# Where a fused graph layer sums its 391 edge blocks: two beside each group of the first pass, three beside the lone first attention, five in every slot of the recurrent cell

## The chip, the core and the metric

The kernel is one program on one core of a Trainium2 chip. TensorE (PE) multiplies matrices, VectorE (DVE) and ScalarE (ACT) work elementwise, GpSimd (POOL) here does nearly nothing but issue indirect DMAs (gathers), and SyncE (SP) issues the plain DMAs. The metric is the device time of one execution in microseconds. The kernel before takes 4251.01 us, the median of three runs (4250.54 to 4254.87).

## The reference

```python
xn = _layernorm(x)                                   # 12500 x 256
msg = xn[src] + relvectors[edge_type]                # 200000 edges, sorted by dst
red = segment_sum(msg, dst)                          # rows summed by destination
x = x + gru_cell(red, xn) + mix(xn)                  # mix: linear attention, norm, 256-1024-256 MLP, norm
x = x + experts(_layernorm(x))                       # 8 experts of three 256x256 layers, softmax gate
```

The linear attention needs `sum over all nodes of phi(k)^T v` before the first query can be answered, so the mixer takes two passes over the nodes. The destinations are drawn as `12500 * u ** 2` and sorted: low nodes have many edges, high ones few.

## The kernel before

The nodes are padded to 25 groups of 4 tiles of 128 rows (512 rows a group). The program has five phases, one after the other: the normalisation of all rows, stored as pairs of 16-bit halves (`norm_phase`); a first pass of the mixer, which projects keys and values and accumulates their product (`mix_phase`, `group_a`); the first attention, of group 0, which stands alone because no group before it is there to be worked on beside it; a second pass (`group_b`), in which group g runs through its MLP while the attention of group g + 1 is computed; the recurrent cell in 24 "slots" (`gru_phase`, `slot`) and a closing loop over the groups whose sums came too late; and the experts.

The segment sum is spread over the three middle phases. The 200000 edges are cut into 391 blocks of 512 edges in order of destination. A block costs POOL four gathers of 128 rows each into one of a ring of four buffers (`msg`, `RING = 4`), DVE a one-hot of the relations (`msg<-edge`) and then, for each 128-row tile of destinations that the block reaches (a **visit**), an addition of an older sum (`keep_red<-ps_seg`) and a one-hot of the destinations (`hot`), and PE eight matmuls per visit (`ps_seg<-msg,hot`). Most blocks reach one tile, those of high nodes two or more. Every engine does its blocks in the order in which they stand in its program; PE signals a finished block (`super_done`) with the first matmul behind it, and POOL may refill a buffer only after the block that last used it is finished.

How many blocks stand beside each group is set by three pairs of numbers, `QA`, `QB`, `QC`, for even and odd groups: 3 and 2 in the first pass, 9 and 9 in the second, 5 and 4 in the slots of the cell. Class `Blocks` gives each block its number and its place in the ring: as many blocks of a pair of groups as fill the ring whole take places 0, 1, 2, 3 in turn, the rest of the pair the places 1, 2. With 5 blocks per pair the places are 0 1 2 3 1, then 0 1 2 3 1: place 1 comes back after two blocks. With 9 they are 0 1 2 3 0 1 2 3 1, with the same short return. With 18 the shortest return is three blocks. The blocks that neither pass takes (the **tail**: those of the highest nodes and two left over) are the cell's.

The names of the trace: `mix_msg<-xn_pairs,mix_edge_a` is a gather of the first pass, `..._edge_b` of the second, `gru_msg` of the cell. `mix_hot`, `gru_hot` are the one-hots; `mix_ps_pa<-mix_wkv` (L704) is the projection of keys and values, L717 the accumulation, L692 and L791 transposes, L747 the query, L761 the attention, L770 its transpose, L781 the output projection. In `norm_moments` and `norm_factors` DVE works out mean and deviation of the attended rows. `gru_x_lo` (L1707) splits the next group's rows into a high and a low part. L884 is the normalising of the next group's rows by ACT, once per group of the first pass; L1752 is an addition that DVE does once per slot.

## Time and profile before

| | us |
|---|---|
| median of three runs | 4251.01 |
| the profiled execution | 4252.35 |
| its span, first to last instruction | 4250.5 |
| first pass, groups (about 140 to 495) | 355 |
| lone first attention (about 495 to 530) | 35 |
| second pass (about 530 to 1730) | 1200 |
| recurrent cell (about 1730 to 2480) | 750 |
| experts (about 2480 to 4250) | 1770 |

The busy share of PE is over nine tenths in most slices of the span, so what a change moves has to be read stage by stage: the busy time of a window beside its length, and in the idle rest who ended each wait. A gather is counted busy on POOL for about a microsecond and is followed by 0.30 us that the trace calls "issue", in which POOL waits for nothing: this 0.30 us is part of the gather's price, and only what an idle time has beyond it is a real wait of POOL.

### The profile page before, as it was taken

How to read it: one execution, taken by the hardware profiler on the slowest of the kernel's cores; microseconds unless marked ns; L12 is line 12 of the kernel's file. 1: busy time of each engine (PE TensorE's matmuls, PEld its weight loads, DVE VectorE, ACT ScalarE, POOL GpSimd, SP SyncE). 2: the span in 40 equal slices, each digit the busy share in tenths (PEclk: the TensorE clock that was granted, in tenths of full speed). 3: DMA queues.
4: the chain of work that ended last, by engine and by line, in shares of the span. 5: the costliest groups of instructions: out<-in, count | busy, mean ns of one | idle time of the engine just before them, and what ended most of it. 6: DMA issues, size and time to landing. Idle time of an engine off the chain costs nothing. (4 is left out here: it accounts for less than half of the span.)

```text
span 4250.5 us, 74134 instructions
## 1 busy us (share of the span) xinstructions
PE 3943.1 (93%) x21542; PEld 3101.9 (73%) x21543; DVE 2693.5 (63%) x6459; ACT 1963.3 (46%) x3120; POOL 1641.8 (39%) x1585
## 2 busy tenths in 40 slices
PE   0689799999999999799999779999999999999999
PEld 0355466676667766577778668888888888888888
DVE  8555556666666666577777666656565656565655
ACT  5443332322332222232223256666666666666666
POOL 2577577777777777566666300000000000000000
PEclk9999999999999999899999989999999999999999
DMA  7666444444444444355555420000000000000000
GB/s 253 206 202 207 153 129 128 129 134 130 139 130 130 128 130 126 121 164 157 167 158 168 130 71 26 11 20 10 17 14 15 15 15 15 14 17 10 20 10 18
DMA packets 250455, 407.44 MB, mean 96 GB/s; under 512 B 43176, under 2 KB 185840, under 8 KB 250224
## 3 DMA queue, kind: packets, MB, share of 16 engines
q0 software_dynamic: 75072, 205.10, 16.6%
q1 hardware_dynamic: 172304, 195.76, 14.4%
q10 hardware_dynamic: 2848, 4.19, 0.3%
q14 instruction: 169, 1.38, 0.1%
q8 instruction: 62, 1.02, 0.1%
HBM read 326.01 MB, written 78.91 MB: 95 GB/s over the span
## 5 line engine op out<-in xcount | busy, mean ns | idle before, releaser
L632 POOL DMA_INDIRECT mix_msg<-xn_pairs,mix_edge_b x900 | 934.3, 1038 | 302.8 <-issue 281.7
L2190 DVE TENSOR_TENSOR moe_act_lo<-moe_act,moe_act_hi 128x512 fp32r<-128x512 f32 (+1 forms) x800 | 540.3, 683 | 510.6 <-ACT moe_act_hi L2058 508.2
L2058 ACT ACTIVATE moe_act<-moe_ps_h,moe_shift,moe_scale 128x512 f32<-128x512 f32 (+1 forms) x800 | 619.3, 774 | 391.7 <-PE moe_ps_h L1909 351.7
L2058 ACT ACTIVATE moe_act_hi<-moe_ps_h,moe_shift,moe_scale 128x512 fp32r<-128x512 f32 (+1 forms) x800 | 611.6, 764 | 0.0
L1334 POOL DMA_INDIRECT gru_msg<-xn_pairs,gru_edge x412 | 425.2, 1032 | 237.8 <-issue 211.1
L1909 PE MATMUL moe_ps_y<-moe_w_hi,moe_act_hi 128*128 128x256 f32 x1568 | 440.7, 281 | 6.1 <-DVE moe_x L2196 3.3
L1909 PE MATMUL moe_ps_y<-moe_w_lo,moe_act_hi 128*128 128x256 f32 x1568 | 437.8, 279 | 0.0
L1909 PE MATMUL moe_ps_y<-moe_w_hi,moe_act_lo 128*128 128x256 f32 x1568 | 437.4, 279 | 0.0
L2203 DVE SCALAR_TENSOR_TENSOR moe_x<-moe_ps_y,moe_gate,moe_x 128x256 f32<-128x256 f32 x784 | 325.5, 477 | 127.1 <-PE moe_ps_y L1909 127.0
L666 PE MATMUL mix_ps_seg<-mix_msg,mix_hot 128*128 128x272 f16 x1360 | 324.6, 280 | 43.4 <-DVE mix_hot L1019 24.8
L823 PE MATMUL mix_ps_pc<-mix_w,mix_h 128*128 128x256 f32 x1600 | 358.0, 379 | 0.5 <-issue 0.3
L632 POOL DMA_INDIRECT mix_msg<-xn_pairs,mix_edge_a x252 | 254.6, 1010 | 203.7 <-issue 104.5
L823 PEld LDWEIGHTS mix_ps_pc<-mix_w,mix_h 128*128 128x128 f32 x1600 | 298.1, 190 | 40.1 <-issue 1.3
L1909 PE MATMUL moe_ps_h<-moe_f_hi,moe_w_hi 128*128 128x512 f32 (+1 forms) x800 | 320.6, 401 | 4.1 <-DVE moe_w_lo L2119 2.1
L668 PE MATMUL mix_ps_seg<-mix_msg,mix_hot 128*128 128x256 f16 x1360 | 321.9, 273 | 0.0
L1909 PE MATMUL moe_ps_h<-moe_f_hi,moe_w_lo 128*128 128x512 f32 (+1 forms) x800 | 314.2, 393 | 0.0
L1909 PE MATMUL moe_ps_h<-moe_f_lo,moe_w_hi 128*128 128x512 f32 (+1 forms) x800 | 314.1, 393 | 0.0
L1909 PE MATMUL moe_ps_h<-moe_act_hi,moe_w_hi 128*128 128x512 f32 (+1 forms) x800 | 313.3, 392 | 0.5 <-ACT moe_act_hi L2058 0.5
L1909 PE MATMUL moe_ps_h<-moe_act_hi,moe_w_lo 128*128 128x512 f32 (+1 forms) x800 | 313.5, 392 | 0.0
L1909 PE MATMUL moe_ps_h<-moe_act_lo,moe_w_hi 128*128 128x512 f32 (+1 forms) x800 | 313.2, 392 | 0.0
L1909 PEld LDWEIGHTS moe_ps_y<-moe_w_hi,moe_act_hi 128*128 128x128 f32 x1568 | 294.8, 188 | 24.4 <-DVE moe_x L2196 13.3
L1909 PEld LDWEIGHTS moe_ps_y<-moe_w_lo,moe_act_hi 128*128 128x128 f32 x1568 | 294.6, 188 | 7.9
(245 smaller groups left out, 7750.9 us busy)
## 6 DMA issues: line engine op xcount, KB each, us to landing
mix_msg<-xn_pairs,mix_edge_b POOLq DMA_INDIRECT x900
xn_turned<-mix_xT SPq DMA_DIRECT2D x26, 512.0 KB, 4.0
mix_xT<-xn_turned SPq DMA_DIRECT2D x26, 512.0 KB
mix_xn<-xn_rows SPq DMA_DIRECT2D x25, 512.0 KB, 4.3
gru_xT<-xn_turned SPq DMA_DIRECT2D x25, 512.0 KB, 3.7
gru_raw<-in_x SPq DMA_DIRECT2D x25, 512.0 KB, 4.7
gru_raw<-mid_rows SPq DMA_DIRECT2D x25, 512.0 KB, 5.7
all_rows<-gru_raw SPq DMA_DIRECT2D x25, 512.0 KB, 3.4
```

The costliest lines, as they stand in the source:

```text
L632: pool.indirect_dma_start(msg[c.place][:, k, 0:2 * D], None, d["pairs"], bass.IndirectOffsetOnAxis(edge[c.u][:, c.q, 0, k:k + 1], 0)).then ...
L666: pe.matmul(to[:, 0:RW], on[:, k, :], msg[c.place][:, k, D:MW], start=(k == 0), stop=False)
L668: ins = pe.matmul(to[:, 0:D], on[:, k, :], msg[c.place][:, k, 0:D], start=False, stop=(k == SC - 1))
L823: ins = pe.matmul(pc[:, j, :], h[:, k, j * P:(j + 1) * P], w2[:, k, :], start=(k == 0), stop=(k == FT - 1))
L1334: pool.indirect_dma_start(msg[c.place][:, k, 0:2 * D], None, d["pairs"], bass.IndirectOffsetOnAxis(edge[u][:, q, 0, k:k + 1], 0)).then_inc ...
L1909: ins = pe.matmul(out, p, q, start=(first and n == 0), stop=(last and n == 2))
L2058: ins = act.activation(t[:, b, 0:tiles * P], p_h[l][b][:, 0:tiles * P], ACT.Relu, scale=scale[:, l, c:c + 1], bias=shift[:, l, c:c + 1])
L2190: dve.tensor_tensor(act_lo[l][e % 2][:, b, 0:tiles * P], act_f[l][:, b, 0:tiles * P], act_hi[l][e % 2][:, b, 0:tiles * P].bitcast(F32), AL ...
L2203: ins = dve.scalar_tensor_tensor(x3[u][:, j, :], p_y[:, j, :], gate[u][:, j, e:e + 1], x3[u][:, j, :], ALU.mult, ALU.add)
```

## The change

Three things change. The even groups of the first pass take two blocks instead of three (`QA` from (3, 2) to (2, 2)); three blocks with an edge list of their own (`edge_p`, `IN_P`) stand beside the lone first attention; and every slot of the cell takes five blocks (`QC` from (5, 4) to (5, 5)). The ring places of the second pass are turned on by one to follow on. In the cell, DVE's split of the next rows (`low_x`) moves from ahead of the third block's one-hot to behind it.

```diff
-QA, QB, QC = (3, 2), (9, 9), (5, 4)
+QA, QP, QB, QC = (2, 2), 3, (9, 9), (5, 5)
@@ class Blocks
-    def __init__(self, beside, groups, column, earlier=()):
+    def __init__(self, beside, groups, column, earlier=(), ahead=0):
-        self.places = [k % RING for k in range(whole)] + [1 + k for k in range(self.pair - whole)]
+        self.places = [(k + ahead) % RING for k in [*range(whole), *range(1, 1 + self.pair - whole)]]
@@
 IN_A = Blocks(QA, GROUPS, 0)
-IN_B = Blocks(QB, GROUPS, sum(QA), IN_A.used)
+IN_P = Blocks((QP, 0), 1, PAIRS * SA + sum(QA) + QB[0], IN_A.used, 1)
+IN_B = Blocks(QB, GROUPS, sum(QA), IN_P.used, 1)
 IN_C = Blocks(QC, GROUPS - 1, 0)
@@ mix_phase, sync
                 edges_b(0, 0)
+                at = IN_P.column % SA
+                sp.dma_start(edge_p[:, :, :, :], a["edges_a"][PAIRS][:, at:at + QP, :, :]).then_inc(edge_p_in, 16)
@@ mix_phase, gpsimd
                 each_group(pool, group_a)
+                for q in range(QP):
+                    gather(IN_P.at(0, 0, q), [edge_p], [edge_p_in])
                 each_group(pool, group_b)
@@ mix_phase, tensor
                 query(0, 1)
-                attend(0)
-                turn_attention(0)
-                project_out(0)
+                segment(IN_P.at(0, 0, 0))
+                attend(0, after=True)
+                segment(IN_P.at(0, 0, 1))
+                turn_attention(0, after=True)
+                segment(IN_P.at(0, 0, 2))
+                project_out(0, after=True)
@@ mix_phase, vector
                 each_group(dve, group_a)
+                def edges_p(q):
+                    c = IN_P.at(0, 0, q)
+                    segment(c, [edge_p], [edge_p_in], c.s + 1 if q < QP - 1 else IN_B.column)
+                edges_p(0)
                 dve.wait_ge(acc_mm, TPG * (GROUPS - 1) + -(-VALID // P))
...
                 ins.then_inc(heads_done, 1)
+                edges_p(1)
...
                 attention(0)
+                edges_p(2)
                 attended(0)
@@ gru_phase, vector, slot
                     blend(g, u, 0)
                     if not final(g):
-                        low_x(g + 1, 1 - u)
                         low_counts(g + 1, g + 1)
                     segment(g, u, i, e + 2)
+                    if not final(g):
+                        low_x(g + 1, 1 - u)
```

VectorE in an even group of the first pass, as it stood: after the third bias (`L1036`, `L1037`) come two blocks in a row, each with its relation one-hot (`mix_msg`), addition (`keep_red`) and one-hot (`mix_hot`), before the fourth bias.

```order
L1036 TENSOR_TENSOR mix_h<-mix_ps_pa,mix_bkv 128x256
L1037 TENSOR_TENSOR mix_h<-mix_ps_pa,mix_bkv 128x2x128
L1012 TENSOR_TENSOR mix_msg<-mix_edge_a,keep_red 128x4x16
...
L993 TENSOR_TENSOR keep_red<-mix_ps_seg,keep_red 128x272
...
L1019 SCALAR_TENSOR_TENSOR mix_hot<-mix_edge_a,keep_red 128x512
...
L1012 TENSOR_TENSOR mix_msg<-mix_edge_a,keep_red 128x4x16
...
L993 TENSOR_TENSOR keep_red<-mix_ps_seg,keep_red 128x272
...
L1019 SCALAR_TENSOR_TENSOR mix_hot<-mix_edge_a,keep_red 128x512
...
L1036 TENSOR_TENSOR mix_h<-mix_ps_pa,mix_bkv 128x256
```

The same place of the changed kernel (its lines are numbered higher by ten):

```order
L1046 TENSOR_TENSOR mix_h<-mix_ps_pa,mix_bkv 128x256
L1047 TENSOR_TENSOR mix_h<-mix_ps_pa,mix_bkv 128x2x128
L1022 TENSOR_TENSOR mix_msg<-mix_edge_a,keep_red 128x4x16
...
L1003 TENSOR_TENSOR keep_red<-mix_ps_seg,keep_red 128x272
...
L1029 SCALAR_TENSOR_TENSOR mix_hot<-mix_edge_a,keep_red 128x512
...
L1046 TENSOR_TENSOR mix_h<-mix_ps_pa,mix_bkv 128x256
```

One block between the two biases is gone, and with it the only place of the first pass where two blocks follow each other on VectorE.

VectorE at the lone first attention: the copies out of the accumulated key-value product (`mix_heads`, eight pairs of which the last stands here), the feature map of the query (`mix_qphi<-mix_ex`), the division (`mix_rec`, `mix_qphi<-mix_ps`), the sum with the projected output (`mix_xn<-mix_ps_pb`). Before:

```order
L1045 SCALAR_TENSOR_TENSOR mix_h<-mix_h 128x256 x2
L1069 COPY mix_heads<-mix_ps_pc 32x32
...
L1070 COPY mix_heads<-mix_ps_pc 32x1
L1100 TENSOR_TENSOR mix_xn<-mix_xn,mix_row 128x1024
L1076 SCALAR_TENSOR_TENSOR mix_qphi<-mix_ex,mix_qphi 128x512 x2
...
L1091 TENSOR_TENSOR mix_qphi<-mix_ps_pa,mix_rec 128x256
L1123 TENSOR_TENSOR mix_xn<-mix_ps_pb,mix_xn 128x1024
```

and now:

```order
L1055 SCALAR_TENSOR_TENSOR mix_h<-mix_h 128x256 x2
L1022 TENSOR_TENSOR mix_msg<-mix_edge_p,keep_red 128x4x16
...
L1029 SCALAR_TENSOR_TENSOR mix_hot<-mix_edge_p,keep_red 128x512
...
L1085 COPY mix_heads<-mix_ps_pc 32x32
...
L1022 TENSOR_TENSOR mix_msg<-mix_edge_p,keep_red 128x4x16
...
L1117 TENSOR_TENSOR mix_xn<-mix_xn,mix_row 128x1024
L1093 SCALAR_TENSOR_TENSOR mix_qphi<-mix_ex,mix_qphi 128x512 x2
...
L1108 TENSOR_TENSOR mix_qphi<-mix_ps_pa,mix_rec 128x256
L1022 TENSOR_TENSOR mix_msg<-mix_edge_p,keep_red 128x4x16
...
L1140 TENSOR_TENSOR mix_xn<-mix_ps_pb,mix_xn 128x1024
```

The first of the three new blocks stands ahead of the copies, the second right behind them, the third behind the division.

VectorE in a slot of the cell, from the first half's blend (`gru_gT`) to the second half's candidate (`L1723`). Before:

```order
L1741 TENSOR_TENSOR gru_gT<-gru_gT,gru_raw 128x512
L1707 TENSOR_TENSOR gru_x_lo<-gru_xT,gru_x_hi 128x512 x2
L1662 TENSOR_TENSOR gru_relc<-keep_red,gru_relc 128x4x16
L1640 TENSOR_TENSOR gru_msg<-gru_edge,keep_red 128x4x16
...
L1647 SCALAR_TENSOR_TENSOR gru_hot<-gru_edge,keep_red 128x512
...
L1723 SCALAR_TENSOR_TENSOR gru_raw<-gru_ps_gate,gru_col,gru_raw 128x512
```

and now:

```order
L1759 TENSOR_TENSOR gru_gT<-gru_gT,gru_raw 128x512
L1680 TENSOR_TENSOR gru_relc<-keep_red,gru_relc 128x4x16
L1658 TENSOR_TENSOR gru_msg<-gru_edge,keep_red 128x4x16
...
L1665 SCALAR_TENSOR_TENSOR gru_hot<-gru_edge,keep_red 128x512
...
L1725 TENSOR_TENSOR gru_x_lo<-gru_xT,gru_x_hi 128x512 x2
L1741 SCALAR_TENSOR_TENSOR gru_raw<-gru_ps_gate,gru_col,gru_raw 128x512
```

The split of the rows has changed places with the block; what stands ahead of the candidate is the same in sum.

## Rows read from the trace of the kernel before

**Rows 1.** Stretches: start:end, length, busy us (count) per engine, PEclk, DMA share, GB/s.
```profile
140.00:495.00 355.00, 321.00 (x1559) 189.41 (x1557) 197.40 (x505) 139.73 (x342) 250.44 (x248) 1.00 0.66 204
495.00:530.00 35.00, 18.18 (x66) 12.35 (x64) 16.88 (x58) 7.35 (x14) 14.05 (x14) 0.74 0.24 73
700.00:1300.00 600.00, 592.55 (x2921) 420.35 (x2920) 377.63 (x1048) 175.64 (x292) 463.69 (x448) 1.00 0.44 132
1978.00:2387.00 409.00, 396.89 (x2320) 320.01 (x2319) 313.64 (x537) 121.15 (x197) 277.63 (x268) 1.00 0.55 165
```

**Rows 2.** Waits of PE, 140 to 495: us in total, times, longest us.
```profile
PE mix_ps_seg L666 <- DVE mix_hot L1019: 20.5, 36, 1.8
PE mix_ps_seg L666 <- DMA mix_msg<-xn_pairs,mix_edge_a: 7.6, 7, 1.7
```

**Rows 3.** Timeline of ACT, L884 of the first pass: start us, length us, instruction.
```profile
144.26 1.08 ACT L884 ACTIVATE mix_qphi<-mix_x1T,keep_nb,keep_rs 128x256 f32<-128x256 f32 x2
...
254.78 2.06 ACT L884 ACTIVATE mix_qphi<-mix_x1T,keep_nb,keep_rs 128x256 f32<-128x256 f32 x4
...
269.99 2.06 ACT L884 ACTIVATE mix_xn<-mix_out,keep_nb,keep_rs 128x256 f32<-128x256 f32 x4
...
282.69 1.57 ACT L884 ACTIVATE mix_qphi<-mix_x1T,keep_nb,keep_rs 128x256 f32<-128x256 f32 x3
...
471.79 1.57 ACT L884 ACTIVATE mix_xn<-mix_out,keep_nb,keep_rs 128x256 f32<-128x256 f32 x3
```

**Rows 4.** Timeline of PE, an even group's second block and what follows it.
```profile
318.73 0.29 PE L666 MATMUL mix_ps_seg<-mix_msg,mix_hot 128*128 128x272 f16 x1 [0.93 <-DVE mix_hot L1019]
...
319.63 1.88 PE L704 MATMUL mix_ps_pa<-mix_wkv,mix_xT 128*128 128x512 f32 x4
```

**Rows 5.** Groups of POOL: count, busy us and mean ns, idle before.
```profile
L1334 POOL DMA_INDIRECT gru_msg<-xn_pairs,gru_edge x412 | 425.2, 1032 | 237.8 <-issue 211.1 <-DMA gru_edge<-in_edges_a 26.7
...
L632 POOL DMA_INDIRECT mix_msg<-xn_pairs,mix_edge_a x252 | 254.6, 1010 | 203.7 <-issue 104.5 <-DMA mix_edge_a<-in_edges_a 98.9 <-PE mix_ps_pa L704 0.3
```

**Rows 6.** Groups of VectorE: the one-hots, one per visit.
```profile
L1647 DVE SCALAR_TENSOR_TENSOR gru_hot<-gru_edge,keep_red 128x512 int32 x147 | 109.3, 743 | 0.1
...
L1019 DVE SCALAR_TENSOR_TENSOR mix_hot<-mix_edge_a,keep_red 128x512 int32 x72 | 53.5, 743 | 0.0
```

**Rows 7.** Timeline of VectorE, one block's preparation, the second pass's first.
```profile
524.91 0.23 DVE L1012 TENSOR_TENSOR mix_msg<-mix_edge_b,keep_red 128x64 f16<-128x64 int32 x1
...
525.82 0.74 DVE L1019 SCALAR_TENSOR_TENSOR mix_hot<-mix_edge_b,keep_red 128x512 int32 x1
```

**Rows 8.** Timeline of PE at the lone first attention, the instructions that waited.
```profile
498.53 5.13 PE L747 MATMUL mix_ps_pa<-mix_xT,mix_wq 128*128 128x512 f32 x8 [3.14 <-DVE mix_heads L1070]
506.21 1.62 PE L761 MATMUL mix_ps_pc<-mix_heads,mix_qphi 128*128 128x132 f32 x12 [2.56 <-DVE mix_qphi L1076]
...
510.47 1.09 PE L770 MATMUL mix_ps_pc<-keep_ident,mix_qphi 128*128 128x128 f32 x8 [2.19 <-DVE mix_qphi L1091]
512.73 1.22 PE L781 MATMUL mix_ps_pb<-mix_wo,mix_bkv 128*128 128x256 f32 x2 [1.17 <-ACT mix_ex L927]
```

**Rows 9.** Timeline of POOL at the same place: the wait after the ring is full.
```profile
533.16 0.95 POOL L632 DMA_INDIRECT mix_msg<-xn_pairs,mix_edge_b  x1 [19.91 <-issue]
```

**Rows 10.** Waits of POOL, 700 to 1300, in the second pass.
```profile
POOL mix_msg L632 <- issue: 128.7, 422, 0.3
```

**Rows 11.** Waits of PE, 1910 to 2420, in the cell.
```profile
PE gru_ps_seg L1360 <- DMA gru_msg<-xn_pairs,gru_edge: 14.8, 14, 2.8
PE gru_ps_seg L1360 <- DVE gru_hot L1647: 3.1, 7, 0.5
```

**Rows 12.** Waits of POOL, 1930 to 2420, in the cell.
```profile
POOL gru_msg L1334 <- issue: 152.0, 300, 6.7
```

**Rows 13.** Timeline of VectorE, L1752 of two slots, fifteen slots apart.
```profile
1978.54 1.23 DVE L1752 TENSOR_TENSOR gru_raw<-gru_ps_px,gru_raw 128x1024 f32<-128x1024 f32 x1 [0.34 <-PE gru_ps_px L1436]
...
2387.52 1.22 DVE L1752 TENSOR_TENSOR gru_raw<-gru_ps_px,gru_raw 128x1024 f32<-128x1024 f32 x1
```

More of the change, by code:

```diff
@@ L130 @@
 SKIPPED = range(PAIRS * SA + QA[0], PAIRS * SA + sum(QA))
-CLOSING = range(SKIPPED.stop + QB[0], FILLED)
+CLOSING = range(IN_P.column + QP, FILLED)
 TAIL_BLOCKS = [*SKIPPED, *CLOSING]
 TAIL = len(TAIL_BLOCKS)
-assert QB[0] == QB[1] == 9 and set(QA) <= {2, 3} and set(QC) <= {4, 5} and EP >= E
+assert QB[0] == QB[1] == 9 and set(QA) <= {2, 3} and set(QC) <= {4, 5} and EP >= E and IN_P.column % SA + QP <= SA
 assert 0 < TAIL <= IN_C.total and TAIL <= P and FILLED + 1 < SUPER
@@ L488, in mix_phase @@
         edge_b = [m.sb(f"edge_b{u}", [P, max(QB), 3, SC], I32) for u in range(2)]
+        edge_p = m.sb("edge_p", [P, QP, 3, SC], I32)
         msg = [m.sb(f"msg{r}", [P, SC, MW], F16) for r in range(RING)]
@@ L526, in mix_phase @@
         edge_a_in = [m.sem(f"edge_a_in{u}") for u in range(2)]
+        edge_p_in = m.sem("edge_p_in")
         edge_b_in = [m.sem(f"edge_b_in{u}") for u in range(2)]
@@ L1058, in group_a @@
                         c = IN_A.at(i, u, q)
-                        segment(c, edge_a, edge_a_in, c.following if more or q < QA[u] - 1 else IN_B.column)
+                        segment(c, edge_a, edge_a_in, c.following if more or q < QA[u] - 1 else IN_P.column)
                     bias(3)
```

## The prediction

> **What bounds the kernel now.** PE, nearly everywhere, so I first cut the span into stretches and compared PE's busy time with each length [rows 1]. In the second pass (700 to 1300) PE is busy 592.6 of 600 us, in the cell (1978 to 2387) 396.9 of 409, in the first pass (140 to 495) only 321 of 355, at the lone first attention (495 to 530) 18.2 of 35. The experts are not touched. The same rows give POOL: a gather lasts 463.69 / 448 = 1.035 us and 0.30 us of issue follow it, so in the second pass POOL needs (1.035 + 0.30) x 448 = 598 of 600 us. POOL is as full there as PE; neither has room. That is the first thing to see: a block moved is not only PE time, it is 4 gathers, some 5.3 us of POOL.
>
> The second view is who ends PE's waits. In the first pass they are one-hots (20.5 us in 36 waits) and gathers (7.6 in 7) [rows 2]. Next come the starts of the normalising, one per group [rows 3]: from 144.26 to 471.79 are 23 groups, 327.5 us. They alternate. The even group with three blocks, 254.78 to 269.99, takes 15.2; the odd one with two, 269.99 to 282.69, takes 12.70.
>
> **The change: first pass.** Visits are counted from the destinations that the reference draws: 487 in all, in 391 blocks. Before, 72 fall in the first pass and 147 in the cell, as the one-hots say [rows 6]; the other 268 are in the second pass. After, it is 60 in the first pass, 4 in the three new blocks, 263 in the second pass and 160 in the cell. The tail still begins late enough: the closing loop has one group to redo in both kernels.
>
> One visit costs PE 319.63 - 318.73 = 0.90 us [rows 4]. But an even group is 2.5 us longer than an odd one, for one block: its second block comes right behind the transposes, where its one-hot is not ready (0.93 us of wait in the same row), and its third often waits for a gather. With two blocks an even group has the order of an odd one, so I take 12.70 for all. The odd group already shows two blocks behind a group of any kind, so that is the nearest row. Nine of the first 24 groups then have a second tile in a block; a further visit costs an addition and a one-hot of VectorE, one behind the other: more than the 0.74 of the one-hot alone [rows 6], less than the 1.65 of a whole preparation [rows 7], I take 1.1. So 23 x 12.70 + 9 x 1.1 = 302, against 327.5: -25.3. The last group loses its third block too, 0.90 and the longest one-hot wait, 1.8 [rows 2]: -2.7. Together **-28.0**. Bounds: if only the visits went, 12 x 0.90 = 10.8 would be saved; if every wait of rows 2 went as well, 10.8 + 20.5 + 7.6 = 39. The group times say 28, and 23 rows of them are better than either end.
>
> **Why gathers won't end waits there.** POOL has 8 gathers per group at 1.010 + 0.30 [rows 5], 10.5 us of 12.7, and with four blocks to a pair a ring place comes back after four blocks instead of two.
>
> **The lone first attention.** Four visits are added, in one, one and two tiles. VectorE prepares a block in 525.82 + 0.74 - 524.91 = 1.65 us [rows 7], a further visit about 1.0. (a) The first stands ahead of the copies for which PE waits 3.14 us [rows 8]: VectorE goes from phi to the copies without a pause, so all of it is on the path, **+1.6**. Its visit on PE lies in the wait of 2.56 before the attention: nothing. (b) The second is prepared while PE computes the query (5.13 us long) and its visit lies in the wait of 2.19: nothing. (c) The third is prepared from the end of the division, 510.4. One-hots at 512.1 and 513.1, so its second visit ends at 514.0 instead of the projection's start at 512.73: **+1.3**; the granted clock is 0.74 in this stretch [rows 1], between the levels of 1.2 and 2.4 GHz, and at the lower one a visit is twice as long: up to +2.2. Queued behind it on VectorE is only the sum with the projection, which waits for PE anyway. If PE keeps the 2.4 GHz level because the gaps are filled, the eight projections, the query and the first visit at half speed come back, some -4. I take **+2.9** in all, from -1 to +5. The 12 more gathers, 16 us, fall in POOL's 19.91 us of standing with a full ring [rows 9], and the second pass still starts with its first buffers filled.
>
> **Second pass.** Five visits fewer: -4.5 if PE alone decides. But POOL never waited for a place there, every idle time was 0.30 [rows 10], and its 36 gathers need 36 x 1.335 = 48.1 us of a group of 48.2 (600 us for 448 gathers). Three of the five visits go in the first eleven groups, where POOL has no room; saved PE time turns into waits for gathers. **-3.0**, from 0 to -4.5.
>
> **The cell.** Thirteen visits more, 13 x 0.91 = +11.8 (blocks without a second tile included, the loop's own branches are in it). A slot takes (2387.52 - 1978.54) / 15 = 27.27 us [rows 13]. Against this: PE waits 14.8 us for gathers and 3.1 for one-hots [rows 11]. The second is what the split behind the one-hot is for: the one-hot comes 1.3 us earlier, the longest of these waits is 0.5, and nobody needs the split before the next slot; -2. The first hangs on POOL. Its gathers were stopped for 152.0 - 300 x 0.30 = 62 us of 490 by a full ring [rows 12], although the average slot needed only 4.5 x 4 x 1.332 = 24.0 us of POOL [rows 5]: place 1 came back after two blocks, so its gather began late and landed late. Now the shortest return is three blocks. One block more is 27.3 / 5 = 5.5 us more for a refill, and the longest wait for a gather was 2.8. So the ring no longer stops POOL at the wrong moment; only its rate counts: 20 x 1.332 = 26.6 of 27.3 us. That fits, with 2 in 100 to spare. Such a rate leaves some waits, half of the 14.8: -7. Sum **+3**, from -6 (all waits gone) to +12 (none gone).
>
> By the rows the gather is 1.010 us long beside a VectorE that is busy 197 of 355 us and 1.036 (277.63 / 268) beside one busy 314 of 409 [rows 1]. In the Trainium skill, "DMA: Bandwidth & Descriptors", section "SWDGE vs HWDGE vs iDMA", the descriptors of a gather are written into SBUF by GpSimd, which VectorE can lock out of it. The direction agrees with the rows. By that rule alone gathers would get longer in the fuller slots; it is rival B's way to be right.
>
> **Sum.** -28.0 + 2.9 - 3.0 + 3 = -25. The profiled execution took 4252.35, 1.3 us over the median shown. 4252.35 - 25.1 = 4227.2; against the median 4226. I predict **4227 us**.
>
> **Rivals.** A, the first pass does not follow the odd group: the three transfers of 512 KB per group, a DMA share of 0.66 [rows 1], hold it at 13.5 us or more. Then 23 x 0.8 = 18 us of the gain are gone: 4245 to 4250. For it: the share is the highest of the kernel; against it: PE's waits name only one-hots and gathers, and a fifth of the gathers is gone. B, slower: the cell becomes POOL's. It decides when 20 gathers and whatever stops them exceed the 27.3 us of a slot. If the ring goes on stopping POOL as now, 62 us in 18 slots or 3.4 per slot, a slot takes 26.6 + 3.4 = 30.0, and 22 slots cost +60 instead of +3: 4227 + 57 = 4284. A gather of 1.12 us instead of 1.03 alone would cost (28.4 - 27.3) x 22 = 24. It beats the gain from 28.6 us per slot on. For it: two parts in a hundred of room. Against: the stops come from the short return. C, the gain of the first pass comes but neither the second pass nor the cell gives anything: -28 + 4 + 0 + 12 = -12: 4240. D, all of it: every gather wait in the cell goes and PE keeps its clock at the first attention: -28 - 1 - 4.5 - 6 = -39.5: 4213.
>
> **Chances.** Forecast 0.57, C 0.15, D 0.14, A 0.07, B 0.07. Faster by over 0.2% (8.5 us, about what a measurement of this kernel tells from no change): forecast, C, D, 0.86. Within 0.2%: most of A, 0.07. Slower: B, 0.07. The range must keep the forecast and most of C and D: 4213 to 4244.
>
> **What would show it.** In the profile after: starts of the normalising 12.7 us apart in even and odd groups, no gather wait of PE in the first pass; the copies about 1.6 us later behind the last phi; the wait for a gather in the second pass a few us; L1752 27.2 to 27.8 us apart, and POOL with idle times little over 0.30 in the cell. A slot of 29 us would show B, groups of 13.5 us A.

## Result: 4197.3 us, twice the gain that was predicted

The changed kernel takes 4197.32 us (median of 4 runs, 4194.41 to 4198.69), the kernel before 4251.11 (median of 4, 4250.54 to 4254.87). The ratio is 0.9868, with a 95% interval of 0.9853 to 0.9883. I had predicted 4227, with a range of 4213 to 4244. The direction was right and no rival came, but the gain is 54 us and not 25, outside the range on the fast side.

The marks of the prediction cut both spans at the same events, and so show where the 54 us lie. The kernel after is read at the shifted lines: L884 is now L894, L1100 is L1117, L1752 is L1770, L1019 is L1029 and L1360 is L1378.

| stretch, by event | before | after | difference | predicted |
|---|---|---|---|---|
| normalising of group 0 to that of group 23 | 327.5 | 295.0 | -32.6 | -25.3 |
| that to the query of the lone first attention | 26.7 | 24.9 | -1.9 | -2.7 |
| query to the residual sum of group 1 | 39.9 | 38.3 | -1.7 | +2.9 |
| that to the residual sum of group 24 (second pass) | 1115.8 | 1110.3 | -5.4 | -3 |
| that to the first sum of the cell | 156.2 | 159.6 | +3.4 | (in the cell) |
| first to 23rd sum of the cell | 602.8 | 586.7 | -16.1 | +3 |
| rest | 1837.3 | 1837.1 | -0.2 | 0 |

The two columns of times differ by 54.4; the first normalising starts 0.2 later, which gives the 54.2 of the two spans (4250.5 and 4196.3 us). The stretches after the change, in the columns of [rows 1]:

```profile
140.00:463.00 323.00, 307.57 (x1464) 182.16 (x1462) 183.58 (x480) 140.59 (x344) 204.88 (x205) 1.00 0.65 206
463.00:497.00 34.00, 21.85 (x100) 14.61 (x101) 19.17 (x57) 7.13 (x12) 17.02 (x18) 0.80 0.33 98
500.00:1612.00 1112.00, 1100.99 (x5421) 778.92 (x5421) 701.24 (x1934) 330.89 (x551) 853.96 (x828) 1.00 0.44 131
1932.00:2338.00 406.00, 401.97 (x2396) 326.89 (x2395) 324.65 (x561) 121.67 (x196) 310.58 (x299) 1.00 0.58 176
```

PE idled 34 us in the first pass of [rows 1] and idles 15.4 in its counterpart after the change, which holds 12 visits fewer. In the cell it idled 12.1 of 409 us and now 4.0 of 406.

**First pass.** The waits of PE, 140 to 463, answer to [rows 2]:

```profile
PE mix_ps_seg L673 <- DVE mix_hot L1029: 5.8, 21, 0.4
PE mix_ps_pc L724 <- DVE mix_h L1055: 5.7, 20, 0.3
PE mix_ps_pa L711 <- ACT mix_xT L904: 1.2, 1, 1.2
PE mix_ps_seg L673 <- issue: 1.0, 5, 0.2
```

The one-hots fell from 20.5 us to 5.8, and none of these waits is over 0.4 us; the wait for a gather (7.6) is gone, as predicted. The timeline of ACT shows the starts of the normalising, as [rows 3]:

```profile
144.48 2.06 ACT L894 ACTIVATE mix_qphi<-mix_x1T,keep_nb,keep_rs 128x256 f32<-128x256 f32 x4
...
182.56 2.06 ACT L894 ACTIVATE mix_xn<-mix_out,keep_nb,keep_rs 128x256 f32<-128x256 f32 x4
195.17 2.06 ACT L894 ACTIVATE mix_qphi<-mix_x1T,keep_nb,keep_rs 128x256 f32<-128x256 f32 x4
...
246.62 2.06 ACT L894 ACTIVATE mix_qphi<-mix_x1T,keep_nb,keep_rs 128x256 f32<-128x256 f32 x4
260.21 2.06 ACT L894 ACTIVATE mix_xn<-mix_out,keep_nb,keep_rs 128x256 f32<-128x256 f32 x4
272.78 2.06 ACT L894 ACTIVATE mix_qphi<-mix_x1T,keep_nb,keep_rs 128x256 f32<-128x256 f32 x4
...
426.55 2.06 ACT L894 ACTIVATE mix_qphi<-mix_x1T,keep_nb,keep_rs 128x256 f32<-128x256 f32 x4
439.44 2.06 ACT L894 ACTIVATE mix_xn<-mix_out,keep_nb,keep_rs 128x256 f32<-128x256 f32 x4
```

A group without a second tile takes 12.5 to 12.6 us (182.56 to 195.17, 260.21 to 272.78). A second tile in the group's first block costs about 1.0 more (246.62 to 260.21, 13.59), one in its second block only 0.3 (426.55 to 439.44, 12.89).

**Lone first attention.** The timeline of PE answers to [rows 8]; the number in brackets is the wait:

```profile
464.30 4.21 PE L754 MATMUL mix_ps_pa<-mix_xT,mix_wq 128*128 128x512 f32 x6 [3.77 <-DVE mix_heads L1086]
471.78 1.62 PE L768 MATMUL mix_ps_pc<-mix_heads,mix_qphi 128*128 128x132 f32 x12 [1.18 <-DVE mix_qphi L1093]
476.03 1.09 PE L777 MATMUL mix_ps_pc<-keep_ident,mix_qphi 128*128 128x128 f32 x8 [1.29 <-DVE mix_qphi L1108]
477.43 0.29 PE L673 MATMUL mix_ps_seg<-mix_msg,mix_hot 128*128 128x272 f16 x1 [0.31 <-DVE mix_hot L1029]
```

The copies are awaited 0.6 us longer, the attention 1.4 us less, the division 0.9 less, and the projection, which waited 1.17 for ACT, does not wait. The granted clock of the stretch is 0.80 and was 0.74.

**Second pass.** Its waits of PE for gathers, 500 to 1612:

```profile
PE mix_ps_seg L673 <- DMA mix_msg<-xn_pairs,mix_edge_b: 0.8, 2, 0.4
```

**The cell.** Waits of PE and of POOL, 1772 to 2338, and VectorE's L1770 in the 1st and 22nd slot:

```profile
PE gru_ps_seg L1378 <- DMA gru_msg<-xn_pairs,gru_edge: 3.8, 5, 1.3
PE gru_ps_seg L1378 <- issue: 1.1, 5, 0.2
```

```profile
POOL gru_msg L1352 <- issue: 129.3, 416, 1.9
```

```profile
1772.55 1.23 DVE L1770 TENSOR_TENSOR gru_raw<-gru_ps_px,gru_raw 128x1024 f32<-128x1024 f32 x1 [0.50 <-PE gru_ps_px L1454]
...
2338.23 1.23 DVE L1770 TENSOR_TENSOR gru_raw<-gru_ps_px,gru_raw 128x1024 f32<-128x1024 f32 x1 [0.50 <-PE gru_ps_px L1454]
```

A slot takes (2338.23 - 1772.55) / 21 = 26.94 us, with 13 visits more than before; it took (2387.52 - 1810.44) / 21 = 27.48. POOL's idle times are 0.31 us on average, as I had said for a ring that stops nothing. But the waits for gathers fell to 3.8, where I had left half of 14.8.

### The profile page after: what moved, and what is told of

Read it like the earlier page. It is cut to its first block and busy times, and to the rows that moved or that the text cites. A ratio compares the mean times of both kernels' runs of the same rounds, so it can differ in the third digit from the quotient of the medians.

```text
span 4196.3 us, 74122 instructions
## 1 busy us (share of the span) xinstructions
PE 3931.6 (94%) x21542; PEld 3103.7 (74%) x21543; DVE 2689.6 (64%) x6459; ACT 1962.6 (47%) x3120; POOL 1636.5 (39%) x1585
## 3 DMA queue, kind: packets, MB, share of 16 engines
q8 instruction: 63, 1.03, 0.1%
## 5 line engine op out<-in xcount | busy, mean ns | idle before, releaser
L1352 POOL DMA_INDIRECT gru_msg<-xn_pairs,gru_edge x452 | 469.8, 1039 | 176.4 <-issue 147.4
L673 PE MATMUL mix_ps_seg<-mix_msg,mix_hot 128*128 128x272 f16 x1308 | 311.5, 280 | 22.1 <-DVE mix_hot L1029 14.6
L1928 PEld LDWEIGHTS moe_ps_y<-moe_w_hi,moe_act_hi 128*128 128x128 f32 x1568 | 295.0, 188 | 24.4 <-DVE moe_x L2215 13.3
L675 PE MATMUL mix_ps_seg<-mix_msg,mix_hot 128*128 128x256 f16 x1308 | 309.2, 273 | 0.0
L1928 PEld LDWEIGHTS moe_ps_y<-moe_w_hi,moe_act_lo 128*128 128x128 f32 x1568 | 294.9, 188 | 0.0
```

What stands on the lines that cost most here:

```text
L673: pe.matmul(to[:, 0:RW], on[:, k, :], msg[c.place][:, k, D:MW], start=(k == 0), stop=False)
L675: ins = pe.matmul(to[:, 0:D], on[:, k, :], msg[c.place][:, k, 0:D], start=False, stop=(k == SC - 1))
L1352: pool.indirect_dma_start(msg[c.place][:, k, 0:2 * D], None, d["pairs"], bass.IndirectOffsetOnAxis(edge[u][:, q, 0, k:k + 1], 0)).then_inc ...
L1928: ins = pe.matmul(out, p, q, start=(first and n == 0), stop=(last and n == 2))
```

## The cause as the trace of the kernel before shows it

Two engines of the kernel before in the same 25 us of the cell tell more than the sums. POOL's timeline:

```profile
1935.49 0.98 POOL L1334 DMA_INDIRECT gru_msg<-xn_pairs,gru_edge  x1 [6.73 <-issue]
1938.39 1.92 POOL L1334 DMA_INDIRECT gru_msg<-xn_pairs,gru_edge  x1 [1.92 <-issue]
1940.61 0.95 POOL L1334 DMA_INDIRECT gru_msg<-xn_pairs,gru_edge  x1 [0.30 <-issue]
...
1960.67 1.37 POOL L1334 DMA_INDIRECT gru_msg<-xn_pairs,gru_edge  x1 [0.30 <-issue]
```

PE's timeline of the same place:

```profile
1944.97 0.29 PE L1360 MATMUL gru_ps_seg<-gru_msg,gru_hot 128*128 128x272 f16 x1 [1.31 <-DMA gru_msg<-xn_pairs,gru_edge]
...
1950.36 0.29 PE L1360 MATMUL gru_ps_seg<-gru_msg,gru_hot 128*128 128x272 f16 x1 [0.75 <-DMA gru_msg<-xn_pairs,gru_edge]
...
1958.38 0.29 PE L1360 MATMUL gru_ps_seg<-gru_msg,gru_hot 128*128 128x272 f16 x1 [2.82 <-DMA gru_msg<-xn_pairs,gru_edge]
...
1959.63 0.42 PE L1360 MATMUL gru_ps_seg<-gru_msg,gru_hot 128*128 128x272 f16 x1
```

POOL stands for 6.7 us, then for 1.9, and after that issues one gather behind the other for over 20 us, at its own pace, without catching up; PE is late three times in these 20 us. The reading is that a long stop of POOL is paid for later; experiment 2 tests it. In the cell before the change nine stops are over 6 us: one of 9.8 as the slots begin and eight of up to 6.7. Right behind the wait of 2.82 PE's matmuls get longer, 0.29 to 0.42 us, and the granted clock of 1955 to 1965 is 0.83, between the levels of 2.4 GHz (1.00, as around it) and 1.2 GHz. It falls behind none of the other waits for gathers in the slots.

The theory to test, called R: place 1 of the ring, which returns after two blocks, causes the long stops, and with it all waits for gathers go. Against it: the uneven demand (theory U), POOL's rate (rival B), the split, and the blocks beside the first attention.

For the cell I use one measure in all profiles below, "cell length": from the residual sum of group 24 to the 25th sum of the cell. It is 815.4 us before and 801.8 after. Five profiles with the changed kernel's cell (the changed kernel twice, and three profiles of kernels altered elsewhere) give 801.8, 803.3, 803.0, 804.5 and 806.6, mean 803.8; a difference under about 3 us says nothing. The kernel before has this profile alone. Kernels that ran together are compared by their ratio to the kernel before.

## Experiments

**1. Five in every slot, alone.** The kernel before with

```diff
-QA, QB, QC = (3, 2), (9, 9), (5, 4)
+QA, QB, QC = (3, 2), (9, 9), (5, 5)
```

> The kernel before with QC (5, 5) alone: five blocks in every slot of the cell until the tail of 103 blocks is used up, ring places 0 1 2 3 0 1 2 3 1 2, so no place comes back after two blocks. Visits as before (147 in the cell), both passes untouched. Theory R (the short return made the cell's gather waits): these fall from 16 us to under 5 and the kernel gains 12 to 16 us, about 4237. Theory P (POOL's rate is too low for five blocks a slot): the waits stay or grow, and the time is 4251 or more. If the whole gain of the changed kernel in the cell were the clock dip of the profiled execution before, it is 4251 too.

Measured: 4238.29 us, ratio 0.9942 (0.9925 to 0.9959), so 23.6 us faster on its chip, more than the 12 to 16 expected. Cell length 794.5, 21.0 less than before. Waits of PE, 1821 to 2379:

```profile
PE gru_ps_seg L1360 <- DVE gru_hot L1647: 5.4, 11, 0.9
PE gru_ps_seg L1360 <- issue: 1.4, 7, 0.3
```

The waits for gathers are gone altogether, and POOL's longest idle time is 1.9. This part of the change alone gives 21 us. But it alters two things at once, the return of the places and the evenness of the slots.

**2. The ring alone.** The kernel before with five and four blocks as they were, and

```diff
+        if self.pair == 9:
+            self.places = [0, 1, 2] * 3
```

> The kernel before (five blocks and four by turns in the cell) with one line more: in the cell the blocks go round the ring places 0, 1, 2 only, so that every place returns after three blocks, where before place 1 returned after two at the end of each pair of slots. Theory R, the return after two blocks is what made PE wait for gathers (16.3 us in 16 waits in the profile of before, and behind the three longest a fall of the clock to 0.83): the waits go and the time falls to that with five in every slot, ratio 0.994, some -24 us. Theory U, the uneven demand (five blocks in one slot, four in the next, and the last slots still full) is the cause: the waits stay, ratio 1.000 within 0.002. Between: with only three places in use each refill starts one block later than it could, so part of the waits may stay.

Measured: 4236.11 us, ratio 0.9957 (0.9941 to 0.9974), 19 us faster where 24 were expected. Cell length 795.5. Waits of PE and of POOL, 1813 to 2387, and below them POOL's before the change, 1810 to 2387:

```profile
PE gru_ps_seg L1362 <- DVE gru_hot L1649: 6.6, 14, 0.8
PE gru_ps_seg L1362 <- issue: 2.2, 11, 0.3
```

```profile
POOL gru_msg L1336 <- issue: 173.9, 380, 4.4
```

```profile
POOL gru_msg L1334 <- issue: 198.0, 376, 9.8
```

This decides between R and U. With one buffer fewer in use and the same uneven slots, PE never waits for a gather. POOL still stands for 173.9 - 380 x 0.30 = 60 us, where it stood for 198.0 - 376 x 0.30 = 85; the longest stop is 4.4, not 9.8. So a large sum of stops need not cost PE anything. That the length of one stop is what counts fits both traces, but the sum fell with it, and no run here changes one without the other.

**3. The short return put back into the changed kernel.** Five in every slot, and place 3 for the last block of a pair, which returns after two:

```diff
+        rest = [1, 3] if self.pair == 10 else range(1, 1 + self.pair - whole)
-        self.places = [(k + ahead) % RING for k in [*range(whole), *range(1, 1 + self.pair - whole)]]
+        self.places = [(k + ahead) % RING for k in [*range(whole), *rest]]
```

> The changed kernel with the cell's last two ring places of a pair 1 and 3 instead of 1 and 2, so that place 3 comes back after two blocks once per pair of slots, as place 1 did before. Theory R: the gather waits of PE in the cell come back, 10 us or more (POOL stopped by the ring at that block, with no room left in its rate to catch up), 4207 to 4215. Theory P: the ring did not matter, 4197.

Measured: 4213.17 us, ratio 0.9883 (0.9866 to 0.9899). Against the changed kernel's 0.9868 the intervals overlap; cell length 811.8, 8.0 over the mean of the five. Waits, 1778 to 2351:

```profile
PE gru_ps_seg L1379 <- DMA gru_msg<-xn_pairs,gru_edge: 5.8, 8, 1.3
PE gru_ps_seg L1379 <- issue: 2.5, 11, 0.3
PE gru_ps_seg L1379 <- DVE gru_hot L1666: 0.6, 1, 0.6
```

The sign is as R says, but R had expected 10 us of waits or more: those for gathers rise from 3.8 to 5.8. Most of the other 6 us is PE itself, busy for 746.0 us over the cell length against 740.5 to 743.2 in the five, for the same 4232 matmuls, and that stays unexplained. POOL is stopped over 0.5 us only six times, the longest 4.4: at 20 gathers per slot it is seldom so far ahead that it finds the place still in use. The short return would then hurt most where POOL has time left, as it had with four blocks in every second slot. So R holds with a condition, that POOL is ahead; the condition is read from the traces, not tested by itself.

**4. The split back in its old place**, in the changed kernel:

```diff
                     if not final(g):
+                        low_x(g + 1, 1 - u)
                         low_counts(g + 1, g + 1)
                     segment(g, u, i, e + 2)
-                    if not final(g):
-                        low_x(g + 1, 1 - u)
```

> The changed kernel with the split of the next rows back ahead of the third block's one-hot. Theory S (the split's place took the 4 us of one-hot waits in the cell): PE waits 4 to 6 us for one-hots again, 4201 to 4203. Rival: those waits belonged to slots whose gathers came late, or are made up elsewhere in the slot; then within 1 us of the changed kernel, 4197.

Measured: 4211.33 us, ratio 0.9878 (0.9861 to 0.9894); cell length 808.2, 4.4 over the mean. Waits, 1778 to 2345:

```profile
PE gru_ps_seg L1378 <- DVE gru_hot L1665: 5.9, 13, 0.7
PE gru_ps_seg L1378 <- issue: 1.3, 6, 0.2
```

Without the split's move 5.9 us of waits for one-hots are back and the 3.8 for gathers go. The move is worth 4.4 us by the cell length and 2.1 by the waits; the intervals of the two ratios overlap.

**5. The split alone**, on the kernel before (the reverse of that diff).

> The kernel before with one edit only: the one-hot of the next block stands ahead of the split of x. Five blocks and four by turns stay, and place 1 still returns after two blocks. In the cell PE waited 4.1 us for one-hots in 9 waits and 16.3 for gathers in 16. By the prediction's step the split is worth -2. Putting the split back in the changed kernel cost 4.8 us in the cell. Theory: the one-hot waits go and the gather waits stay or grow, since the gathers are late at other blocks: -2 to -5, ratio 0.9988 to 0.9995, within the interval of no change. Rival: with short returns the earlier visit only waits for its gather instead, 0.

Measured: 4253.37 us (10 runs), ratio 0.9984 (0.9974 to 0.9993): 6.6 us faster, a little more than expected. Cell length 806.2, 9.2 less than before. Waits, 1825 to 2400:

```profile
PE gru_ps_seg L1360 <- DMA gru_msg<-xn_pairs,gru_edge: 15.8, 14, 3.1
PE gru_ps_seg L1360 <- issue: 1.8, 8, 0.3
```

The one-hot waits are gone, the gather waits stay. The two edits of the cell act on different waits. The one-hot waits that went are 4.1 of the 9.2 us; 5.0 more are PE itself, busy for 730.5 us over the cell length against 735.5 before, for the same 4128 matmuls. A part of that is the clock: here a wait of 3.1 us for a gather stands in the same slot as the one of 2.8 before, and the clock does not fall. So the fall is no necessary part of what the ring costs.

**6. A fifth gather per block**, in the changed kernel's cell:

```diff
+                        pool.indirect_dma_start(
+                            spare[c.place][:, :], None, d["pairs"].rearrange("n (c e) -> (n c) e", e=64),
+                            bass.IndirectOffsetOnAxis(edge[u][:, q, 0, 0:1], 0)
+                        ).then_inc(gathered[c.place], 16)
-                        pe.wait_ge(gathered[c.place], 16 * SC * (c.turn + 1))
+                        pe.wait_ge(gathered[c.place], 16 * (SC + 1) * (c.turn + 1))
```

> The changed kernel with a fifth gather for each block of the cell, 64 elements of a row per partition, into a tile of its own that nobody reads; PE waits for it with the others. It measures how far POOL's rate is from being the bound, rival B's claim. If a gather costs 1.34 us of POOL whatever its size, a slot of five blocks needs 25 x 1.34 = 33.5 us of POOL instead of 26.8: slots of 33.5 instead of 26.9, 22 x 6.6 = +145 us. If a small gather costs half a large one, 30.2 a slot, +70. If the slot stays at 27, POOL was never near the bound.

Measured: 4331.25 us (2 runs), ratio 1.017 (1.0145 to 1.0195), which is some 129 us over the changed kernel. From the 2nd to the 22nd slot a slot takes 33.4 us. Groups of POOL and the waits of PE, 1795 to 2420:

```profile
L1353 POOL DMA_INDIRECT gru_msg<-xn_pairs,gru_edge x377 | 385.5, 1022 | 114.9 <-issue 114.6 <-PE gru_ps_gate L1429 0.3
L1357 POOL DMA_INDIRECT gru_spare<-xn_pairs,gru_edge x94 | 97.7, 1040 | 28.6 <-issue 28.6
```

```profile
PE gru_ps_seg L1383 <- DMA gru_spare<-xn_pairs,gru_edge: 75.0, 33, 4.4
```

The rate follows the sum: 25 x (1.03 + 0.30) = 33.3. Rival B's threshold was the right one, and 20 gathers stay under it, with 26.6 of 26.9 us. At 20 gathers POOL costs PE next to nothing, at 25 the slot is as long as POOL needs.

**7. The short return in the first pass**, in the changed kernel:

```diff
+        cyc = [0, 1, 2, 1] if self.pair == 4 else [k % RING for k in range(whole)]
-        self.places = [(k + ahead) % RING for k in [*range(whole), *range(1, 1 + self.pair - whole)]]
+        self.places = [(k + ahead) % RING for k in [*cyc, *range(1, 1 + self.pair - whole)]]
```

> The changed kernel with the four blocks of a pair of groups of the first pass on the places 0, 1, 2, 1 instead of 0, 1, 2, 3, so that place 1 returns after two blocks. Question: is the first pass 4.6 us shorter than the 28 that I predicted because the ring gives the gathers time? Theory V: there POOL needs 10.5 us of a group's 12.6 and a block comes each 6.3 us, so a return after two blocks is still early enough; the groups stay at 25.1 to 26.4 us a pair and the wait for gathers under 3 us in all. Theory R as in the cell: place 1 is free too late, PE waits about 1 us in every pair of groups, +12 to +20 us, ratio 0.990.

Measured: 4203.68 us, ratio 0.9869 (0.9853 to 0.9886), as the changed kernel. Pairs of groups take 25.1 to 26.4 us as there. POOL, 150 to 432.5:

```profile
POOL mix_msg L638 <- issue: 83.0, 162, 6.7
POOL mix_msg L638 <- PE mix_ps_pc L725: 30.3, 10, 3.9
```

POOL is stopped for up to 6.7 us and PE does not wait for a gather once. So a stop of that length is harmless where POOL has time to make it up (8 gathers, 10.5 of 12.6 us); in the cell before the change it was not, where a stop in a slot of four blocks is followed by one of five (20 gathers, 26.6 of 27 us). Theory V holds. With two blocks in every group the ring of the first pass does not matter. What no run shows is whether the 7.6 us of waits for gathers with three and two blocks would have gone by another ring alone.

**8. Nothing beside the lone first attention**: the changed kernel with QP = 0, its three blocks in the tail, and the places of the second pass turned on by one more; the closing loop then has two groups to redo.

```diff
-QA, QP, QB, QC = (2, 2), 3, (9, 9), (5, 5)
+QA, QP, QB, QC = (2, 2), 0, (9, 9), (5, 5)
```

> The changed kernel without the three blocks beside the lone first attention; the cell takes 116 blocks, 164 visits. Counted from the destinations, the closing loop then has two groups to redo instead of one, about +42 us (the loop takes 42 us per group in both profiles). In the stretch from the last normalising of the first pass to the second pass's second group (63.2 us in the changed kernel): if the three blocks cost what I predicted (+2.9), it shrinks to 60; if they pay for themselves by the clock, it grows. Four visits more in the cell, +3.6. Sum 4197 + 42 + 3.6 - 3 = 4240, or 4243 to 4245 if the blocks are free.

Measured: 4240.95 us, ratio 0.9945 (0.9928 to 0.9961), some 33 us over the changed kernel (26 to 40 by its interval), where 43 to 48 were expected. I take "attention length" from the normalising of group 22 to the residual sum of group 1: 74.9 us here. The six profiles of kernels with the changed kernel's code at this place have 73.8 to 78.1, mean 76.1. So three blocks with four visits, 3.6 us of PE, cost about 1.2, a difference within the scatter of the six. The waits show how: with nothing there PE waits 2.4 us for the copies, 2.5 before the attention, 2.2 for the division and 1.2 before the projection, with the blocks 3.8, 1.2, 1.3 and none. The line of the copies:

```profile
PE mix_ps_pa L748 <- DVE mix_heads L1076: 2.4, 1, 2.4
```

What the three blocks save is above all the second group of the closing loop: the last two sums stand 40.5 us apart here, and the changed kernel has no such group.

**9. The preparation behind the copies**, in the changed kernel, run twice as the same kernel:

```diff
-                edges_p(0)
...
+                edges_p(0)
                 edges_p(1)
```

> The changed kernel with VectorE's preparation of the first block beside the lone first attention put behind the copies of the heads, instead of ahead of them. If the preparation lies on the path, as the prediction had it, PE's wait for the copies (3.77 us now, 3.14 before) gets 0.6 to 1.6 us shorter and the time falls by as much, unless the block's visit is late behind the query. Rival: PE waits for the late one-hot instead, and nothing is gained (0, to +1).

> The kernel with the first block's preparation behind the copies a second time, unaltered. Its first profile had 72.6 us from the start of the last normalising but one to the start of the residual sum of the second attention, against 76.0 and 78.1 in two profiles of the changed kernel, with a granted clock of 0.95 instead of 0.91 and 0.89 in that stretch. If the gain is real, this profile has 72 to 73.5 and a clock of 0.94 to 0.96 again; if it was the draw of one execution, 76 to 78.

Measured: 4194.99 us, ratio 0.9855 (0.9839 to 0.9872), and 4203.75, ratio 0.9872 (0.9856 to 0.9889). The wait of PE for the copies, in the first and in the second of them:

```profile
PE mix_ps_pa L754 <- DVE mix_heads L1085: 2.4, 1, 2.4
```

```profile
PE mix_ps_pa L754 <- DVE mix_heads L1085: 2.2, 1, 2.2
```

The wait falls from 3.8 by 1.4 and 1.6, so the preparation did stand on the path for most of its 1.65 us. The attention length is 72.6 and 75.2 with clocks of 0.95 and 0.93; the second is neither the 72 to 73.5 of a real gain nor the 76 to 78 of an accident. The difference of 2.6 us between them is no larger than that between executions of the same code, and the total shows none. Whether the kernel gains by it stays open.

**10. Five blocks beside the lone first attention**, the last two behind the projection, with the preparation behind the copies as in experiment 9 and the ring places of the new blocks and of the second pass turned on by one more:

```diff
-QA, QP, QB, QC = (2, 2), 3, (9, 9), (5, 5)
+QA, QP, QB, QC = (2, 2), 5, (9, 9), (5, 5)
...
                 project_out(0, after=True)
+                segment(IN_P.at(0, 0, 3), alone=True)
+                segment(IN_P.at(0, 0, 4), alone=True)
```

> The changed kernel with the preparation put behind the copies, and five blocks beside the lone first attention instead of three: the last two behind the output projection, where PE stands for the normalising. Three blocks there cost 1.9 us in all by the starts of normalising and of the attention's end in two profiles (358.1 us with them, 356.2 without), though PE computed four visits, 3.6 us. Theory G, the gaps hide work: two more blocks cost under 1 us there and take two visits, 1.8 us, out of the cell; with the preparation moved -2 to -4 us against the changed kernel. Rival: VectorE is the path of this stage, so two preparations of 1.65 us lengthen it by 3.3: +1 to +2.

Measured: 4203.84 us, ratio 0.9882 (0.9865 to 0.9898); expected were 2 to 4 us less than the changed kernel, which has 0.986 beside it. The attention length is 73.1, so the two blocks cost nothing there, as theory G says, and the cell length is 798.3. Yet nothing is gained: the second pass takes 1123.1 us instead of the 1111.3 of the first kernel of experiment 9. Its stretch and the waits of PE in it:

```profile
498.00:1621.00 1123.00, 1099.82 (x5419) 776.30 (x5418) 700.00 (x1932) 330.61 (x549) 870.11 (x830) 1.00 0.43 130
```

```profile
PE mix_ps_seg L673 <- DMA mix_msg<-xn_pairs,mix_edge_b: 13.2, 11, 2.1
```

20 gathers, 26.6 us, no longer fit the 19.9 that POOL stood there [rows 9]; the second pass begins with POOL behind, and as it has no time left (830 gathers at 1.048 + 0.30 are 1119 of 1123 us) it stays behind. Of the 12 us that the pass is longer, 8.4 lie in the first four groups (196.3 instead of 187.9 us), in which POOL issues 146 gathers instead of 138. Over the whole pass the gathers are also longer, 1.049 us on average instead of 1.032, and why stays open. The rival that I had named, VectorE, was not it.

**The changed kernel once more**, as reference:

> The changed kernel once more, unaltered, beside the kernels of this call. It gives the reference for them on their chip. Expected 0.9868 of the kernel before, as measured (0.9853 to 0.9883), and in the cell the same picture as in the first profile of it: some 4 us of waits for gathers, none for one-hots. If the gain of 54 us were an accident of one chip, the ratio would come out nearer to the 0.994 that was predicted.

Measured: 4196.46 us, ratio 0.986 (0.9843 to 0.9876), the cell waits 3.8 us for gathers again. The gain comes again. No experiment beats the changed kernel by more than the measurement tells.

## Why the prediction was half of the gain

**What bounds the kernel: right.** PE is the bound nearly everywhere, and nearly every gain is a wait of PE or a visit.

**First pass, -28.0 predicted, -34.5 measured; mechanism right, two terms mis-sized.** The term 23 x 12.70 took the odd group before the change as clean; a clean one takes 12.55 after it, so 3.4 us more. Where the 0.15 us lie stays open: the waits of PE that show are 0.6 to 0.7 us in both. The term 9 x 1.1 for second tiles: 1.0 to 1.3 holds in a group's first block, where VectorE's one-hot is awaited, but in the second block it is 0.3. Measured, the nine cost 5.9 us in all, 4 us less. (The prediction's own terms give 302.0, so -25.5 and not the -25.3 written there.) The last group gave 1.9 of its 2.7. Rival A did not come. By experiment 7 the ring matters nothing with two blocks a group.

**Lone first attention, +2.9 predicted, -1.7 measured.** Part (a), +1.6, is real as a mechanism (experiment 9: 1.4 to 1.6 of wait; experiment 8: 1.4), but was added to a wait of 3.14 that is 2.4 in experiment 8, where nothing stands ahead of the copies either, and most of it is given back by the next two waits: the attention is awaited 1.4 us less than before. Part (c), +1.3, did not show; the projection does not wait. The clock rose, 0.74 to 0.80, which I had only in the range (-1); the measured -1.7 lies outside even that. By experiment 8 the blocks themselves cost about 1.2, so the failed step is to count (a) and (c) in full and the other waits as they were. How the other 3 us divide between clock and execution stays open: kernels with the same code differ here by 4 us, with clocks of 0.89 to 0.95.

**Second pass, -3.0 predicted, -5.4 measured.** The failed step is that saved PE time "turns into waits for gathers" as POOL is full. The waits for gathers are 0.8 us (2.3 before), and five visits of 0.90 with these 1.5 us come to 6. The gathers became shorter, 857.54 / 826 = 1.038 us before and 852.86 / 827 = 1.031 after, so that POOL kept the pace; why they did stays open. POOL at 99% of the time delays PE little as long as it starts ahead; experiment 10, where it starts behind, shows the other side, +12 us.

**The cell, +3 predicted, -12.7 measured (-16.1 and +3.4): the largest miss.** By the cell lengths of the runs, five in every slot gave 815.4 to 794.5, -21.0, where I had -7 (experiment 1); the 13 visits with the rest of the change +13.7 to 808.2 (experiment 4; I had 11.8); the split -4.4 to 803.8 (I had -2). These are links of one chain and add up by themselves; each has the scatter of 3 us. The failed step is "such a rate leaves some waits, half of the 14.8". I had the right cause, the short return, and the right condition, 26.6 us of POOL under the slot's length. Then I kept half of the waits all the same, as if a supplier near its rate had to be late. It need not be with three or four blocks of buffer: experiments 1 and 2 have no such wait at all, and the changed kernel, with 13 visits more, has 3.8 us. Of the 21.0 us of experiment 1, 16.3 are the waits for gathers of the whole cell. Nearly all of the rest is PE itself: over the cell length it is busy 735.5 us before, 731.8 in experiment 1 and 730.7 in experiment 2, for the same 4128 matmuls. Some 1.5 us of this is the slower clock, in one slot: PE is busy 26.6 us in it, against 25.0 in experiment 2 and 25.2 in experiment 5, each with 144 matmuls. As experiment 5 has the waits without the fall, this part may belong to the one execution that was profiled; what makes up the other 2 to 3 us stays open.

**Rival B** was priced by the sum of POOL's stops (62 us), assumed to stay. They went: 129.3 - 416 x 0.30 leaves 4.5 us. Experiment 2 shows that 60 us of stops can cost nothing, but at 18 gathers a slot, not at 20. The gather hardly got longer beside a fuller VectorE: 310.58 / 299 = 1.039 us against 1.036. Of the two rows that the prediction set side by side, 1.010 beside a VectorE busy 197 of 355 us and 1.036 beside 314 of 409, a third of [rows 1] would have warned: 1.035 beside 378 of 600. The Trainium skill, "DMA: Bandwidth & Descriptors", section "SWDGE vs HWDGE vs iDMA", has VectorE, in its 2-port mode, lock GpSimd out of the part of SBUF into which it writes descriptors. The prediction took from it that gathers would grow with VectorE's work; the step here is under 1%, far from the 1.12 us that was priced at 24 us.

**The range.** All four stretches missed to the same side. Only the first pass lies within its bounds (39); the attention (-1), the second pass (-4.5) and the cell (-6) are all past their fast ends. The cell's end (-6) counted every wait of [rows 11] as gone, but those were read from 1910 on, where the whole cell has 16.3 and 4.1 us, and it left out that PE's own time would fall. Rival D, which took the fast ends, came to -39.5, and the range stopped there.

## What to carry to other kernels

Look at how long a supplier is stopped in one piece, and not only at how long in all. In these runs a stop costs the consumer where the supplier has no time left afterwards to make it up, and a place of a ring that returns early gives the longest stops just when the supplier is ahead. Where the rate fits and the ring holds several blocks, most or all of such waits can go, not half of them: ask what would still make the supplier late. The least disturbed group of a disturbed stretch can still be dearer than a clean one.

## What the runs showed of the hardware

- A gather's time on GpSimd does not depend on its bytes here: 64 elements of fp16 per partition (128 B) took 1.040 us, 512 elements (1024 B) 1.022 in the same stretch (experiment 6, one pair of sizes). By the Trainium skill, "Perfetto Trace Analysis", section "DMA Instruction — SWDGE (GPSIMD)", the profiled interval of such a DMA ends with the making of its descriptors, not with the movement; that an eighth of the bytes took no less time agrees.
- PE's matmuls went from 0.29 to 0.42 us right behind a wait of 2.8 us in a busy stretch, with a granted clock of 0.83 from 1955 to 1965. Such a wait does not always do it: experiment 5 has one of 3.1 us at the same place, with a clock of 1.00 around it.
- The same code at the lone first attention got a granted clock between 0.89 and 0.95 in different executions, and took 73.8 to 78.1 us.
